# Routing and scattering the tokens of an expert layer in two parts, with the last chunk of the shared MLP behind the experts

### Which function is being tuned?

```python
x = x + 0.5 * ffn(layernorm(x))
x = x + attn(layernorm(x))
x = x + 0.5 * ffn(layernorm(x))

def ffn(residual):                      # all in float32
    a = layer_norm(residual) * nw + nb
    # router: the best of 8 experts for each token; an expert takes its
    # first 512 tokens in the order of the tokens, and drops the others
    gates = softmax(a @ wg); idx = argmax(gates)
    place = exclusive cumsum of one_hot(idx) over the tokens; keep = place < 512
    moe = keep * gate * (gelu(a @ w1[idx] + b1[idx]) @ w2[idx] + b2[idx])
    shared = gelu(a @ res_w1 + res_b1) @ res_w2 + res_b2      # inner width 1024
    coef = softmax(a @ res_coef)                              # two values
    return shared * coef[0] + moe * coef[1] + residual
```

### What was edited?

`FIRST` = 7 and `LAST` = 15 replace `NC` as the number of the first expert's chunk and as that of the last chunk of all. The shared MLP of the tokens of chunk 7 runs as chunk 15, behind expert 7, and the experts are chunks 7 to 14.

The router's decision is made in two parts of 16 tiles. Part 0 is chosen at the end of chunk 1, counted and placed in chunk 2 (count behind down(0), place at k = 1, address at k = 3, weigh at k = 5), and ex_of(0) runs on ACT at k = 2. Part 1 stands where the whole stood, in chunk 4. The sums of `count` run over all tiles with the mask of part 1 set to zero at first, so `place` still scans all 32. POOL scatters tiles 0 to 5, then makes norm 7, then scatters tiles 6 to 15, and tiles 16 to 31 after part 1. Chunks 1 and 2 are written out instead of looped, and the loop of chunks 5 and 6 is chunk 5 alone.

Chunk 6 is now the one ahead of the experts. `turn_slots(0)` stands behind its down(6), `slots_T(0)` behind its last gelu, `first_weights` 0 and 1 at k = 6 and 7, and `split_x_hi` for expert 0 behind them instead of ahead of the last `split_h`; `first_weights(2)`, `tokens_of(0)` and `first_weights(3)` follow, and then `empty`.

The last chunk's result is added when all experts' rows have been stored. In layer 1 its x is stored to the output early, the experts' rows are added there as those of the others, and then its 512 rows are read back into y, updated in two halves and stored again.

```diff
+FIRST = NC - 1
+LAST = FIRST + NE
+PARTS = ((0, NT // 2), (NT // 2, NT))
...
             norm(0)
-            with pool.Fori(1, NC) as a:
+            with pool.Fori(1, NC - 1) as a:
                 norm(a)
-
+            pool.wait_ge(s["y_kept"], NC - 1)
+            pool.wait_ge(s["scatter_ready"], 1)
+            pool.wait_ge(s["zeroed"], 16 * (TOKENS // CH))
+
+            scatter(0, 6)
+            norm(NC - 1)
+            scatter(6, PARTS[0][1])
             pool.wait_ge(s["y_kept"], NC)
...
+            pool.wait_ge(s["scatter_ready"], 2)
+            scatter(*PARTS[1])
             pool.wait_ge(s["scattered"], 16 * NT)
...
+            def mlp_before_experts(c, beside, after):
+
+                for k in range(NK):
+                    m.split_h(dve, c, k, False)
+                    for f in beside.get(k, ()):
+                        f()
+                dve.wait_ge(s["e_aT_ready"], 1)
+                m.split_x_hi(dve, c + 1, aT[:])
+                m.split_x_lo(dve, c + 1, aT[:])
+                for f in after:
+                    f()
+                empty(c)
...
+            mlp(1, False, also(norms(1), {7: [lambda: choose(0)]}))
+            mlp(2, False, also(norms(2), {1: [lambda: place(0)], 3: [lambda: address(0)], 5: [lambda: weigh(0)]}))
+            mlp(3, False, norms(3))
+            mlp(4, False, {0: [lambda: mix_of(NC - 1), lambda: choose(1)], 2: [lambda: place(1)],
+                           3: [lambda: address(1)], 4: [lambda: weigh(1)]})
+            with dve.Fori(5, FIRST - 1) as c:
                 mlp(c)
...
-            mlp(NC - 1, False, {1: [lambda: tokens_of(0)],
-                                **{2 + k: [lambda k=k: first_weights(k)] for k in range(W_AHEAD)}}, last=True)
+            mlp_before_experts(FIRST - 1, {6: [lambda: first_weights(0)], 7: [lambda: first_weights(1)]},
+                               [lambda: first_weights(2), lambda: tokens_of(0), lambda: first_weights(3)])
             expert(0, 0, first=True)
...
             expert(NE - 1, 1, last=True)
+            mlp_last()
...
+            m.tensor_chunk(pe, 2, weights, False, {**norms(2), 0: lambda: count(0), 2: lambda: turn_after_placing(5)})
...
-            m.tensor_chunk(pe, NC - 1, weights, False, {2: lambda: turn_slots(0, True)})
+            m.tensor_chunk(pe, FIRST - 1, weights, False, {6: lambda: turn_slots(0, True)})
             with pe.Fori(0, NE - 1) as e:
                 expert(e)
             expert(NE - 1, last=True)
+            m.tensor_chunk(pe, LAST, weights)
...
+            def empty_last():
+
+                c, half = NC - 1, TT // 2
+                dve.wait_ge(s["stored"], 16 * TT * NE)
+                if last_layer:
+                    dve.wait_ge(s["last_in"], 16)
+                dve.wait_ge(m.down_done, LAST * NK + NK)
+                for n in range(2):
+                    for t in range(n * half, (n + 1) * half):
+                        i = v.tensor_tensor(part[:, t, :], m.down_ps[t][:, 0:D], b2[:], ALU.add)
+                    i.then_inc(m.evacuated, 1)
+                    dve.wait_ge(m.evacuated, LAST + n + 1)
+                    for t in range(n * half, (n + 1) * half):
+                        x = y[:, t, :] if last_layer else x_all[:, c * TT + t, :]
+                        i = v.scalar_tensor_tensor(x, part[:, t, :], c0[:, c * TT + t:c * TT + t + 1], x, ALU.mult, ALU.add)
+                    i.then_inc(s["updated"], 1)
```

More of the change, by code:

```diff
@@ L591, in mlp, with mlp_last @@
                 empty(c)
+            def mlp_before_experts(c, beside, after):
[9 more added lines that the diff above has]
+                empty(c)
+            def mlp_last():
+                for k in range(NK):
+                    m.split_h(dve, LAST, k, False)
+                empty_last()
             def norms(c):
@@ L675, in weigh @@
-            def weigh():
-                dve.wait_ge(s["ex_ready"], 1)
-                link(v.tensor_reduce(t0[:], ex[:], AX, ALU.add))
-                link(v.reciprocal(rec[:], t0[:]))
-                v.tensor_tensor(y_all[:, :, D + 1], rec[:], c1[:], ALU.mult).then_inc(s["scatter_ready"], 1)
-            mlp(4, False, {0: [lambda: mix_of(NC - 1), choose], 2: [place], 3: [address], 4: [weigh]})
-            with dve.Fori(5, NC - 1) as c:
+                i = v.tensor_tensor(locs[:], locs[:], before, ALU.add)
@@ new lines, in place, with address @@
+                i.then_inc(s["placed"], 1)
+                dve.wait_ge(s["placed"], part + 1)
+                link(v.tensor_tensor(eq[:, r], locs[:].rearrange("p e t -> p t e")[:, r], hot[:, r], ALU.mult))
+                link(v.tensor_reduce(loc[:, r], eq[:, r], AX, ALU.add))
+            def address(part):
+                r = slice(*PARTS[part])
+                spare = mem["spare"][:, r]
+                link(v.tensor_scalar(keep[:, r], loc[:, r], float(CAP), None, ALU.is_lt))
+                link(v.tensor_tensor(t1[:, r], loc[:, r], base[:, r], ALU.add))
+                link(v.tensor_tensor(t1[:, r], t1[:, r], spare, ALU.subtract))
+                link(v.tensor_tensor(t1[:, r], t1[:, r], keep[:, r], ALU.mult))
+                link(v.tensor_tensor(t1[:, r], t1[:, r], spare, ALU.add))
+                v.tensor_copy(scatter_at[:, r], t1[:, r])
@@ new lines, in weigh, with also @@
+            def weigh(part):
+                r = slice(*PARTS[part])
+                dve.wait_ge(s["ex_ready"], part + 1)
+                link(v.tensor_reduce(t0[:, r], ex[:, r], AX, ALU.add))
+                link(v.reciprocal(rec[:, r], t0[:, r]))
+                v.tensor_tensor(y_all[:, r, D + 1], rec[:, r], c1[:, r], ALU.mult).then_inc(s["scatter_ready"], 1)
+            def also(at, more):
+                return {k: at.get(k, []) + more.get(k, []) for k in set(at) | set(more)}
+            mlp(1, False, also(norms(1), {7: [lambda: choose(0)]}))
```

161 lines of the change are left out of this document (84 added, 77 removed).

### What did one profiled run look like?

How to read it: one execution, slowest core, us unless ns; L and a number is a source line. 1 busy time by engine, 2 the same in 40 slices (tenths; PEclk the granted TensorE clock), 3 DMA queues, 4 the chain that set the end, 5 groups by cost and what they waited for, 6 DMA issues and landing times. The chain is left out here.

```text
span 1360.5 us, 29269 instructions
## 1 busy us (share of the span) xinstructions
PE 1226.1 (90%) x11173; PEld 916.0 (67%) x11173; DVE 919.6 (68%) x2031; ACT 711.7 (52%) x1032; POOL 308.5 (23%) x283
## 2 busy tenths in 40 slices
PE   5999949999999269999999999979999689999994
PEld 4999838999999134443444443438998469999984
DVE  5776605788886366787786867576775236888782
ACT  4555414445454036777776778755555134544541
POOL 2120450012121101122221222231220700223233
PEclk8999959999999579999999999998999789999997
DMA  9502120234441362340332303015103311455632
GB/s 269 171 1 70 52 74 16 77 123 144 137 147 47 95 120 35 52 79 18 43 62 40 64 3 63 2 41 136 47 16 93 118 47 62 110 146 139 151 84 28
DMA packets 143915, 109.45 MB, mean 80 GB/s; under 512 B 73084, under 2 KB 131784, under 8 KB 143816
## 3 DMA queue, kind: packets, MB, share of 16 engines
q1 hardware_dynamic: 134600, 91.22, 25.6%
q0 software_dynamic: 9216, 16.85, 5.5%
HBM read 57.06 MB, written 34.21 MB: 67 GB/s over the span
## 5 line engine op out<-in xcount | busy, mean ns | idle before, releaser
L243 ACT ACTIVATE f_h<-f_up,vecT 128x512 f32<-128x512 f32 x256 | 177.0, 691 | 410.2 <-PE f_up L232 319.9
L1337 ACT ACTIVATE a_probs<-a_S 128x1024 f32<-128x1024 f32 (+3 forms) x320 | 272.9, 901 | 78.1 <-PE a_S L1236 41.0
L253 DVE TENSOR_TENSOR f_h_lo<-f_h,f_h_hi 128x512 fp32r<-128x512 f32 x256 | 176.2, 691 | 180.3 <-ACT f_h_hi L243 151.8
L1232 PE MATMUL a_S<-a_QT,a_KT 128*32 128x512 f16 (+3 forms) x2560 | 173.4, 353 | 14.4 <-DMA a_QT<-a_Qf 7.9
L243 ACT ACTIVATE f_h_hi<-f_up,vecT 128x512 fp32r<-128x512 f32 x256 | 174.9, 683 | 0.0
L264 PE MATMUL f_down<-f_w_hi,f_h_hi 128*128 128x256 f32 x512 | 148.5, 290 | 13.3 <-issue 9.1
L1232 PEld LDWEIGHTS a_S<-a_QT,a_KT 128*32 128x32 f16 x2560 | 59.8, 96 | 145.9 <-ACT a_probs L1337 75.9
L265 PE MATMUL f_down<-f_w_lo,f_h_hi 128*128 128x256 f32 x512 | 147.7, 289 | 11.0 <-issue 10.9
L266 PE MATMUL f_down<-f_w_hi,f_h_lo 128*128 128x256 f32 x512 | 148.3, 290 | 8.9 <-issue 8.9
L1510 DVE TENSOR_TENSOR a_probs<-a_probs 128x1536 f32<-128x1536 f32 (+1 forms) x60 | 126.2, 2103 | 39.9 <-ACT a_probs L1337 39.1
L1253 PE MATMUL a_cx<-a_probs,a_V 128*32 128x512 f32 (+3 forms) x1280 | 145.5, 530 | 0.6 <-ACT a_probs L1337 0.6
(11 more groups left out here) (182 smaller groups left out, 2330.3 us busy)
## 6 DMA issues: line engine op xcount, KB each, us to landing
f_aT_all<-in_L_ffn_inter_w SPq DMA_DIRECT2D x32, 512.0 KB, 4.4
f_aT_all<-in_L_ffn_output_w SPq DMA_DIRECT2D x32, 512.0 KB, 5.4
slots_in<-f_zeros SPq DMA_DIRECT2D x16, 516.0 KB, 12.3
f_aT_all<-slots_in SPq DMA_DIRECT2D x16, 516.0 KB, 4.8
out<-x_all SPq DMA_DIRECT2D x9, 512.0 KB
x_all<-in_L_attn_x SPq DMA_DIRECT2D x8, 512.0 KB, 9.2
moe_rows<-f_zeros SPq DMA_DIRECT2D x8, 512.0 KB, 8.0
a_moe<-moe_rows SPq DMA_DIRECT2D x6, 512.0 KB, 4.0
```

What stands on the lines that cost most here:

```text
L243: i = self.nc.scalar.activation(to, self.up_ps[k % UP_BANKS][:], ACT.Gelu_apprx_tanh, bias=bias)
L253: nc.vector.tensor_tensor(lo, h, hi, ALU.subtract).then_inc(self.h_split, 1)
L1232: last = nc.tensor.matmul(S[hp][k:k + DH, i, lo:CH], KT[:, h, j * P + k:j * P + k + DH], QT[:, c % 2, h, lo:CH], start=True, stop=not diag)
L1337: nc.scalar.activation(probs[:, q % P_RING, hp * 2:hp * 2 + 2, lo:CH], S[hp][:, :, lo:CH], ACT.Exp).then_inc(exp_done[hp], 1)
```

### How long did it take before?

| what | us |
|---|---|
| median of three runs | 1354.74 |
| profiled execution, its time | 1362.24 |
| its span | 1360.5 |
| PE busy | 1226.1 (90%) |
| DVE busy | 919.6 (68%) |
| ACT busy | 711.7 (52%) |
| POOL busy | 308.5 (23%) |

### What was predicted before the run?

PE was taken to set the time, with two holes a layer, in the shared MLP and at the layer's end. 5.8 - 39 + 16.6 - 19.3 = -35.9 us took the median 1354.7 to 1319 (1309 to 1330); overall range 1298 to 1336.

### Faster or slower?

The kernel now needs 2.9% less time.

The changed kernel takes 1317.21 us, the median of four executions (1313.98 to 1318.18), against 1354.74 for the kernel before: a ratio of 0.9711, with a 95% interval of 0.9689 to 0.9733. The forecast was 1319. The profiled execution is the fastest of the four, 1313.98 us with a span of 1312.0; the one of the kernel before was 7.5 us above its median. So the two profiles differ by 48.5 us where the medians differ by 37.5, and the difference has to be taken apart with that in mind.

A forecast was written before the change was run, and what follows sets the result against it.

The forecast's parts named there:

- the likeliest case: Whole kernel: the terms sum to -35.9 us, giving 1319 us (1309 to 1330); chance 0.57.
- A: Routing in chunks 1 and 2: more work on DVE, PE and ACT costs +2.9 us a layer, between 1 and 4.
- B: Chunk 5, PE starved while scatters stream: 8 us stay of 27.8 (layer 1: of 27.2), both layers win 39.
- C: Door to expert 0: PE waits at turn_slots(1) for expert 1's rows; +8.3 us a layer, both layers +16.6.
- D: Layer ends: the moved chunk's matmuls hide the last give_back; -11.3 us in layer 0, -8 in layer 1.
- Part 0 at no starvation: Chunks 3 and 4: six scatters, a gap of nine us, then ten in 12.7 us starve nothing.
- third rival: Part 0 starves PE as part 1 does: 8 us more in each layer, 1335 us; chance 0.15 together with the fourth.
- Starvation begins after 17 us of streaming: Chunk 5: PE's issue starves once scatters have streamed for about 17 us; part 1's starvation begins 17.4 us in.
- Ends 4 us behind the last: Chunk 5: PE's starvation ends 4.1 us behind the last scatter, so it lasts 7.0 us instead of 27.5.
- second, slower rival: Chunks 3 and 5: starvation goes by scatters issued in the layer, gaps don't reset it; 33 us a layer, 1369 us; chance 0.07.
- The first: Chunk 5: the starvation goes entirely, having just begun where part 1 ends; 1303 us; chance 0.19.
- fourth rival: Six scatters run into norm 7, delaying transposes and router up to 7.6 us a layer, 1319 to 1334; chance 0.15 with the third.

The follow-up runs named there:

- one_block: The changed kernel with all 32 scatters issued as one block once the second part is placed, norm 7 ahead of them: 1346.78 us, ratio 0.9921.
- paced: The changed kernel with its 32 scatters spread over the steps of the MLP by semaphore waits: 1294.59 us, ratio 0.9543 to the kernel before.
- before_paced: The kernel before, routing whole, its 32 scatters tied to MLP steps, three in two steps, and some chunk 7 work one to four steps later: 1302.57 us, ratio 0.9608.
- door: The changed kernel with only the work leading into expert 0 laid out as in the kernel before's last shared chunk: 1303.01 us, ratio 0.9612.
- half_rows: one_block with each scatter carrying the rows of 64 partitions instead of 128: 1357.24 us, ratio 1.0008 to the kernel before.

### Why was the prediction right, and where it was not?

The forecast of the time was right by 2 us, and by its total the likeliest case came. That it came so close was luck, as the terms show. Term by term, both layers together, by the profile:

| term | forecast | measured |
|---|---|---|
| A, routing in chunks 1, 2 (and 4) | +5.8 | +2.4, and -1.3 in chunk 4 |
| B, starvation | -39 | -29.8 |
| C, door | +16.6 | +12.0 |
| D, tails | -19.3 | -24.3 |
| sum | -35.9 | -41.0 |

The medians say -37.5. So B was 9 us too hopeful, the other three together were 14 us too dark, and the errors cancelled. one_block parts them by timing alone: -28.4 for B, and -10.7 for A, C and D, for which the forecast had +3.1.

**A.** choose(0) is free, as forecast: chunk 1 took 27.89 us in both kernels. Chunk 2 pays 1.2 us, near the lower bound of 1. The step that failed is the laying out of DVE's work one behind the other until k = 6, which made 1.6 us; PE paid little beyond the 0.9 us of count's own matmuls. That the routing of half the tokens makes chunk 4 cheaper, by 0.65 us, was not in the sum.

**B.** The size for chunk 5 was nearly right, 30.9 us against "about 31" in layer 0 and 33.7 in layer 1; its reasons weren't. "Part 0 at no starvation" failed: chunk 3 pays 4.0 and 2.5 us. The third rival had that, with 8 us a layer. "Starvation begins after 17 us of streaming" failed: it had been read from PE alone. In the same stretch of the kernel before, ACT was late before PE:

```profile
173.42 0.69 ACT L243 ACTIVATE f_h<-f_up,vecT 128x512 f32<-128x512 f32 x1 [7.26 <-remote]
```

The up that this gelu needs had ended at 166.19, 14.3 us behind the first scatter, and the gelu before it was already 1.5 us late from 163.4 on, at 11.5 us. In the changed kernel DVE was late from 159.64 on, 7.8 us behind the first scatter of part 1. That is not the aftermath of part 0, for in layer 1 of one_block, where no scatter goes before, DVE is as late and as soon, 3.8 us, with its input ready 7.7 us behind the first scatter (1037.3):

```profile
1048.83 1.42 DVE L593 TENSOR_TENSOR f_part<-f_down,f_b 128x256 f32<-128x256 f32 x4 [4.93 <-remote]
```

So one row of about six scatters is enough for DVE or ACT to be late. "Ends 4 us behind the last" failed for PE, which ran again from 167.5, ahead of the last scatter at 171.86; ACT was late once more after it, at 174.79 instead of 171.7. And it is not PE's issue alone: in chunk 5 PE waited for ACT. What holds is the direction, less in shorter streams. The second, slower rival, by which the count decides and no pause helps, is refuted by paced and before_paced. The first, by which no starvation is left, failed: 19.0 us of it stayed in the two chunks 5.

**C.** The chain was right link by link: tokens_of(0) behind first_weights(2), ended at T + 27.6 against 27.8 forecast; PE 1.0 us late at expert 0's first matmul; one wait at turn_slots(1). The term that was mis-sized is the landing of expert 1's rows, taken as 0.5 + 4.8 us; from the load's start to PE's transpose it took 3.9. So PE idled 3.6 us instead of 5.5. PE was busy 2.2 us longer in layer 0 (25.58 against 23.42 us with nothing in the way) and 0.6 in layer 1. The granted clock was 0.94 in layer 0 and 1.00 in layer 1, so of these the clock has about 1.6 us in layer 0 and nothing in layer 1, where 1.5 was assumed for each. The run door shows the whole term as avoidable.

**D.** Layer 0: 15.4 became 3.6 us, forecast 4.1. Layer 1: 18.5 became 6.0, forecast 8.9 and then 10.5. The landing of the final store was mis-sized: 4.8 us, from a load of 516 KB, where the store of half of that landed 2.1 us after its issue. And the 1.6 us that I left for something unknown behind the landing were not there, 0.4 us were: what follows scatters at the end of a block doesn't follow this store.

The fourth rival, scatters that delay norm 7, did not come: POOL's norm waited 1.4 us for its variances, behind the six scatters.

### What carries over to other kernels?

When all engines fall silent together and the profile gives "issue" as the reason, look at what POOL is doing: in this kernel a row of indirect DMAs without pauses held up engines that have nothing to do with it. Ask first which engine is late with its input ready, since the others only wait for it. Spread such DMAs over the work, tied to its steps by a semaphore that is counted up anyway, before splitting the work itself; check in the trace that the gates were not all open already. And whatever leads from one stage into the next (here reading a token list that lets a load go) belongs ahead of work that only has to be done some time.

### What was unexpected of the hardware?

Scatters issued 1.26 us apart make DVE or ACT late somewhere between the sixth and the eleventh of a row, and PE itself between the ninth (chunk 3 of the changed kernel) and the sixteenth (one_block). At 1.195 us ACT stood still for 24.2 us with its input ready, and PE with it; at 1.38 us the loss was a quarter to a third less in the execution that was traced, and one each 2.9 us cost nothing. Half the rows and half the bytes in each scatter did not help. In the starved stretch of one_block the starts of PE's matmuls stand multiples of about 0.7 us apart. What is scarce, the trace doesn't show, and no run here settled it: not the DMA engines' load (a quarter busy) and not the loop. Instruction blocks are not settled: the trace lists none in the starved stretches (in half_rows none between 155.8 and 194.8, while ACT came back at 180.57), which shows that ACT came back without one, and not what it had waited for. How long a pause must be before a row counts as forgotten is open too: 5.3 us between two rows of eight left a loss of 3.9 us.
